# Context rows held partly twice on the partitions of a slot-attention and mixture-of-experts kernel

**Profile.** One profiled execution on the slowest core, in us unless ns is written; L12 is line 12 of the kernel. 1 busy time (PEld: TensorE's weight loads), 2 busy tenths in 40 slices (PEclk: granted clock), 3 DMA queues, 4 the chain that ended last, 5 costly groups with the idle time before them and its releaser, 6 DMA issues.

```text
span 246.0 us, 3881 instructions
## 1 busy us (share of the span) xinstructions
PE 232.2 (94%) x1168; PEld 183.6 (75%) x1168; DVE 198.8 (81%) x448; ACT 168.1 (68%) x310; POOL 109.1 (44%) x95
## 2 busy tenths in 40 slices
PE   6898899999999999999887999999999999999993
PEld 4677688888888888777555887788667886778871
DVE  7578667778787787998999997979989799785561
ACT  4774578777687776767767456776667776687760
POOL 5546343535534456022257630546424554345640
PEclk9999999999999999999999799999999999999999
DMA  6960000000000000000000000010000100001001
GB/s 175 325 176 4 0 0 4 0 0 0 0 0 0 0 3 3 0 0 0 3 0 0 0 1 4 0 43 0 3 0 0 43 0 0 0 1 44 3 0 43
DMA packets 7934, 5.39 MB, mean 22 GB/s; under 512 B 435, under 2 KB 7407, under 8 KB 7919
## 3 DMA queue, kind: packets, MB, share of 16 engines
q1 hardware_dynamic: 6687, 4.62, 6.6%
q10 hardware_dynamic: 1232, 0.59, 1.0%
HBM read 4.16 MB, written 1.05 MB: 21 GB/s over the span
## 4 chain that ended last, share of the span: by engine, by line
PE 47%; issue 19%; DVE 18%; POOL 10%; ACT 4%; POOLq 0%; DVEq 0%; ACTq 0%
PE bank L932 11%; PE bank L933 10%; PE bank L934 10%; POOL g_lo L334 8%; PE bank L984 4%; DVE work L915 4%; PE bank L1032 4%; PE bank L1017 3%; DVE xn_tok L576 2%; POOL ln_r L271 2%; ACT g_hi L496 1%; DVE zd L624 1%; PE bank L940 1%; DVE g_lo L842 1%; ACT work L520 1%
## 5 line engine op out<-in xcount | busy, mean ns | idle before, releaser
L334 POOL TENSOR_TENSOR g_lo<-work,g_hi 128x512 fp32r<-128x512 f32 x40 | 52.5, 1317 | 66.8 <-ACT g_hi L496 66.6
L496 ACT ACTIVATE g_hi<-work 128x512 fp32r<-128x512 f32 x72 | 45.3, 629 | 24.7 <-DVE work L915 24.0
L915 DVE TENSOR_TENSOR work<-work,bank 128x512 f32<-128x512 f32 x64 | 43.4, 681 | 12.8 <-ACT work L520 12.0
L520 ACT ACTIVATE work<-bank 128x512 f32<-128x512 f32 x72 | 42.0, 587 | 8.1 <-PE bank L934 7.9
L932 PE MATMUL bank<-g_lo,w_hi 128*128 128x512 f32 x72 | 30.3, 421 | 3.6 <-POOL g_lo L334 1.4
L932 PE MATMUL bank<-in_lo,w_hi 128*128 128x512 f32 (+1 forms) x72 | 30.0, 416 | 0.0
L934 PE MATMUL bank<-in_hi,w_hi 128*128 128x512 f32 (+1 forms) x72 | 28.9, 401 | 0.0
L933 PE MATMUL bank<-in_hi,w_lo 128*128 128x512 f32 (+1 forms) x72 | 28.8, 400 | 0.0
L934 PE MATMUL bank<-g_hi,w_hi 128*128 128x512 f32 x72 | 28.7, 398 | 0.0
L933 PE MATMUL bank<-g_hi,w_lo 128*128 128x512 f32 x72 | 28.7, 398 | 0.0
L842 DVE TENSOR_TENSOR g_lo<-work,g_hi 128x512 fp32r<-128x512 f32 x32 | 22.4, 700 | 3.7 <-ACT g_hi L496 3.4
(11 more groups left out here) (148 smaller groups left out, 543.2 us busy)
## 6 DMA issues: line engine op xcount, KB each, us to landing
x_tok<-in_x_dram SPq DMA_DIRECT2D x4, 256.0 KB, 5.0
w_ffn<-in_L_ffn_Wu_dram SPq DMA_DIRECT2D x1, 1024.0 KB, 7.7
out_dram<-h_t SPq DMA_DIRECT2D x4, 256.0 KB, 2.3
w_ffn<-in_L_ffn_W_dram SPq DMA_DIRECT2D x2, 128.0 KB, 6.6
gru_nat<-in_L_xattn_gru_wih_dram ACTq DMA_DIRECT2D x1, 192.0 KB, 4.2
gru_nat<-in_L_xattn_gru_whh_dram ACTq DMA_DIRECT2D x1, 192.0 KB, 4.6
ctx_tok<-in_ctx_dram SPq DMA_DIRECT2D x1, 154.0 KB
wk_nat<-in_L_xattn_Wk_dram ACTq DMA_DIRECT2D x1, 64.0 KB, 3.2
```

The lines of the kernel that those rows point to most:

```text
L334: nc.gpsimd.tensor_tensor(g_lo[:, f % HLR, :], gc[:, f % GR, :], g_hi[:, f % HLR, :].bitcast(fp32), ALU.subtract).then_inc(g_lo_ready, 1)
L496: nc.scalar.activation(g_hi[:, f % HLR, :], src[:, f % GR, :], ACT.Copy).then_inc(g_hi_ready, 1)
L520: nc.scalar.activation(g[:, f % GR, :], UP[f % UPR][:], ACT.Gelu).then_inc(gelu_done, 1)
L915: nc.vector.tensor_tensor(gc[:, f % GR, :], g[:, f % GR, :], CB[e % 2][:], ALU.mult).then_inc(scaled, 1)
```

**Starting point.**

| | us |
|---|---|
| median of 3 runs (lowest to highest) | 247.69 (247.38 to 249.33) |
| the profiled execution's own time | 247.77 |
| its span in the trace | 246.0 |
| TensorE matmul (PE) busy in the span | 232.2 (94%) |
| VectorE (DVE) busy | 198.8 (81%) |
| ScalarE (ACT) busy | 168.1 (68%) |
| GpSimd (POOL) busy | 109.1 (44%) |

**Computes.**

```python
def xattn(slots, P, Wq, Wk, Wv, wih, whh, bih, bhh, slot_w, input_w):
    Pn = rmsnorm(P, input_w)                        # P: 4 x 77 x 128 context rows
    k_proj, v_proj = Pn @ Wk.T, Pn @ Wv.T
    for _ in range(3):
        q_proj = rmsnorm(slots, slot_w) @ Wq.T      # slots: 4 x 512 x 128
        scores = einsum('bkd,bmd->bkm', q_proj, k_proj) * 128 ** -0.5
        attn = softmax(scores, axis=-2)             # over the slots
        attn = attn / (attn.sum(-1, keepdims=True) + 1e-6)
        updates = einsum('bkm,bmd->bkd', attn, v_proj)
        slots = gru_cell(updates, slots, wih, whh, bih, bhh)
    return slots

x = x + xattn(layernorm(x), ctx_1024, ...)
x = x + ffn(layernorm(x), ...)                      # 8 experts, top 2, and a shared one
```

**Patch.** Each batch's context rows now stand on all 128 partitions: rows 0 to 76 on partitions 0 to 76, and once more, rows 0 to 31 on partitions 77 to 108, rows 64 to 76 on 109 to 121; rows 32 to 63 of what is derived from them are written to partitions 96 to 127 of `vals_y` and `attn_y` by copies. `vals_x`/`attn_x` and `vals_y`/`attn_y` hold high and low parts such that two products over 128 rows add up to the three products over 77. The keys, scores, softmax and values are made for 128 rows in place of 77. Below is the core of the diff.

```diff
+    LOW1, LOW2, LOW3 = slice(0, 32), slice(32, 64), slice(64, M)
+    AGAIN1, AGAIN2, AGAIN3 = slice(M + 1, M + 33), slice(96, P), slice(M + 33, 2 * M - 31)
...
         def _(sp):
             sp.dma_start(x_tok[:, 0:NT, :], x_v[:, 0:NT, :]).then_inc(in_x[0], 16)
-            sp.dma_start(ctx_tok[:], ctx_in.rearrange("b m d -> m b d")).then_inc(in_ctx, 16)
+            ctx_v = ctx_in.rearrange("b m d -> m b d")
+            sp.wait_ge(ctx_cleared, 1)
+            sp.dma_start(ctx_tok[0:M], ctx_v).then_inc(in_ctx, 16)
+            sp.dma_start(ctx_tok[AGAIN1], ctx_v[LOW1]).then_inc(in_ctx, 16)
+            sp.dma_start(ctx_tok[AGAIN3], ctx_v[LOW3]).then_inc(in_ctx, 16)
...
-            nc.gpsimd.memset(vals_hi[:].bitcast(fp32), 0.0).then_inc(pads_zeroed, 1)
-            nc.gpsimd.memset(attn_hi.bitcast(fp32), 0.0).then_inc(pads_zeroed, 1)
+            nc.gpsimd.memset(attn_y.bitcast(fp32), 0.0).then_inc(pads_zeroed, 1)
...
-                nc.scalar.activation(vals_hi[0:M, b, :], VALS[b][0:M, 0:GATES], ACT.Copy,
+                nc.scalar.activation(vals_y[:, b, :], VALS[b][:, 0:GATES], ACT.Copy,
                                      scale=ctx_rms[:, b:b + 1]).then_inc(vals_hi_ready, 1)
+
+            def vals_top(b):
+
+                act.wait_ge(vals_moved, b + 1)
+                nc.scalar.activation(vals_x[0:M, b, :], vals_y[0:M, b, :].bitcast(fp32), ACT.Copy).then_inc(vals_set, 1)
...
-                    nc.scalar.activation(attn_hi[0:M, b % 2, :], attn[:], ACT.Copy).then_inc(attn_hi_ready, 1)
+                    nc.scalar.activation(attn_x[:, b % 2, :], attn[:], ACT.Copy).then_inc(attn_hi_ready, 1)
...
                                          accum_out=esum[:, p:p + 1]).then_inc(exp_ready, 1)
+                if on(0, STEPS - 1):
+                    if lo == 0:
+                        act.wait_ge(pads_zeroed, 1)
+                    nc.scalar.activation(attn_y[AGAIN2, b % 2, :], attn[LOW2, :], ACT.Copy).then_inc(attn_moved, 1)
                 if on(-2, STEPS - 3) and lo != -1:
                     high_half((b + 2) % B)
...
-            body(0, 0, 0, lambda: first_slots(3))
+
+            def last_slots():
+                for b in range(B):
+                    vals_top(b)
+                first_slots(3)
+
+            body(0, 0, 0, last_slots)
...
         def _(dve):
+            nc.vector.memset(ctx_tok[64:P], 0.0).then_inc(ctx_cleared, 1)
             nc.vector.memset(w_hi[:, 0:S].bitcast(fp32), 0.0).then_inc(idle_ready, 1)
...
-            nc.vector.memset(work[64:PAD, 4:6, :], 1.0).then_inc(one_row_set, 1)
...
-            nc.vector.memset(vals_lo[:].bitcast(fp32), 0.0).then_inc(vlo_zeroed, 1)
...
-                nc.vector.scalar_tensor_tensor(vals_lo[0:M, b, :], VALS[b][0:M, 0:GATES], ctx_rms[:, b:b + 1],
-                                               vals_hi[0:M, b, :].bitcast(fp32), ALU.mult, ALU.subtract).then_inc(vals_ready, 1)
+                nc.vector.scalar_tensor_tensor(vals_x[:, b, :], VALS[b][:, 0:GATES], ctx_rms[:, b:b + 1],
+                                               vals_y[:, b, :].bitcast(fp32), ALU.mult, ALU.subtract).then_inc(vals_ready, 1)
+
+            def vals_move(b):
+                dve.wait_ge(vals_ready, b + 1)
+                nc.vector.tensor_copy(vals_y[AGAIN2, b, :], vals_x[LOW2, b, :].bitcast(fp32)).then_inc(vals_moved, 1)
...
-                nc.vector.tensor_tensor(attn_lo[0:M, p, :], attn[:], attn_hi[0:M, p, :].bitcast(fp32),
+                nc.vector.tensor_tensor(attn_y[0:M, p, :], attn[0:M, :], attn_x[0:M, p, :].bitcast(fp32),
                                         ALU.subtract).then_inc(attn_split, 1)
...
-                    nc.vector.reciprocal(rsum[0:M, p:p + 1], esum[:, p:p + 1]).then_inc(rsum_ready, 1)
+                    nc.vector.reciprocal(rsum[:, p:p + 1], esum[:, p:p + 1])
+                    nc.vector.reciprocal(weigh[0:M, p:p + 1], esum[0:M, p:p + 1]).then_inc(rsum_ready, 1)
...
             def last_norm():
+                vals_move(2)
                 vals_low(3)
                 normalise(3, 1, 3, 2)
+                vals_move(3)
...
-                    last = nc.tensor.transpose(dst[0:M, j * P:(j + 1) * P], factors[:, j:j + 1].broadcast_to([P, M]),
+                    last = nc.tensor.transpose(dst[:, j * P:(j + 1) * P], factors[:, j:j + 1].broadcast_to([P, P]),
                                                ident[:])
...
-                    return split_mm(dst[:], vals_hi[:, b, cols_of], vals_lo[:, b, cols_of], attn_hi[:, b % 2, :],
-                                    attn_lo[:, b % 2, :], start=start)
+                    nc.tensor.matmul(dst[:], vals_x[:, b, cols_of], attn_x[:, b % 2, :], start=start, stop=False)
+                    return nc.tensor.matmul(dst[:], vals_y[:, b, cols_of], attn_y[:, b % 2, :], start=False, stop=True)
...
                 if on(0, STEPS - 1):
+                    if lo == 0:
+                        pe.wait_ge(vals_set, B)
+                    pe.wait_ge(attn_moved, k + 1)
                     pe.wait_ge(attn_split, k + 1)
                     context(RB, 0, False).then_inc(r_done, 1)
```

More of the change, by code:

```diff
@@ L78, in slot_attention_moe_kernel @@
         x_tok = sb("x_tok", [P, B * NT, D])
-        ctx_tok = sb("ctx_tok", [M, B, D])
+        ctx_tok = sb("ctx_tok", [P, B, D])
         wq_nat = sb("wq_nat", [P, D])
@@ L106, in slot_attention_moe_kernel @@
         whh_lo = sb("whh_lo", [P, GATES], f32r)
[L107 to L115, removed]
+        ctx_t = sb("ctx_t", [P, B * P])
+        ctx_ss = sb("ctx_ss", [P, B])
+        ctx_ms = sb("ctx_ms", [P, B])
+        ctx_rms = sb("ctx_rms", [P, B])
+        keys = sb("keys", [P, B * P])
+        keys_hi = sb("keys_hi", [P, B * P], f32r)
+        keys_lo = sb("keys_lo", [P, B * P], f32r)
+        vals_x = sb("vals_x", [P, B, GATES], f32r)
+        vals_y = sb("vals_y", [P, B, GATES], f32r)
         bn = sb("bn", [P, 2, NT, 6])
@@ L133, in slot_attention_moe_kernel @@
         inv_sum = sb("inv_sum", [P, NT])
[L134 to L143, removed]
+        rms_b = sb("rms_b", [P, S])
+        score = work[:, 2:4, :]
+        smax = sb("smax", [P, 2])
+        nmax = sb("nmax", [P, 2])
+        expo = work[:, 4:6, :]
+        esum = sb("esum", [P, 2])
+        rsum = sb("rsum", [P, 2])
+        weigh = sb("weigh", [PAD, 2])
+        attn = sb("attn", [P, S])
+        attn_x = g_hi[:, 0:2, :]
+        attn_y = g_lo[:, 0:2, :]
         tr = sb("tr", [P, S])
@@ L147, in slot_attention_moe_kernel @@
         rn = sb("rn", [P, S])
-        ctx_sq = rn[0:M, :]
+        ctx_sq = rn[:]
         pre = sb("pre", [P, S])
@@ L190, in slot_attention_moe_kernel @@
             "pads_zeroed ident_zeroed ident_ready mask_set mask_ready ones_ready powers_ready")
-        selsum_ready, sel_ready, cwrow_zeroed, one_row_set, eps_row_set = sems(
-            "selsum_ready sel_ready cwrow_zeroed one_row_set eps_row_set")
-        vlo_zeroed = sem("vlo_zeroed")
+        selsum_ready, sel_ready, cwrow_zeroed, ctx_cleared, eps_row_set = sems(
+            "selsum_ready sel_ready cwrow_zeroed ctx_cleared eps_row_set")
+        vals_moved, vals_set, attn_moved = sems("vals_moved vals_set attn_moved")
         idle_ready, cols_done, cols_copied, bias_sum, bias_ready = sems(
@@ L302, in _ @@
             pool.wait_ge(ctx_mean, 1)
-            nc.gpsimd.tensor_tensor(ctx_rms[:], ctx_ms[:], powers[0:M, 0:B], ALU.pow).then_inc(ctx_rstd, 1)
+            nc.gpsimd.tensor_tensor(ctx_rms[:], ctx_ms[:], powers[:, 0:B], ALU.pow).then_inc(ctx_rstd, 1)
             variance_to_rstd(2, 0)
@@ L306, in _ @@
             body(-1, (-1) % B, -1)
-            nc.gpsimd.memset(attn_lo.bitcast(fp32), 0.0).then_inc(pads_zeroed, 1)
             variance_to_rstd(3, 1)
@@ L356, in _ @@
             act.wait_ge(ctx_turned, 1)
-            nc.scalar.activation(ctx_t[:], bank[3][:, 0:B * M], ACT.Copy).then_inc(ctx_copied, 1)
+            nc.scalar.activation(ctx_t[:], bank[3][:], ACT.Copy).then_inc(ctx_copied, 1)
             def first_slots(b):
@@ L391, in body @@
                     act.wait_ge(attn_ready, k + 1)
-                    nc.scalar.activation(attn_hi[0:M, b % 2, :], attn[:], ACT.Copy).then_inc(attn_hi_ready, 1)
+                    nc.scalar.activation(attn_x[:, b % 2, :], attn[:], ACT.Copy).then_inc(attn_hi_ready, 1)
                 if on(-1, STEPS - 2):
                     p = (b + 1) % 2
-                    if lo == -1:
-                        act.wait_ge(one_row_set, 1)
                     act.wait_ge(nmax_ready, k + 2)
@@ L419, in body @@
                     act.wait_ge(rms_spread, k + 3)
-                    nc.scalar.activation(rms_b[:], RMSB[0:M, :], ACT.Copy).then_inc(rms_copied, 1)
+                    nc.scalar.activation(rms_b[:], RMSB[:], ACT.Copy).then_inc(rms_copied, 1)
                 if on(0, STEPS - 4):
@@ L424, in context_sums @@
             def context_sums():
-                act.wait_ge(in_ctx, 16)
+                act.wait_ge(in_ctx, 48)
                 for b in range(B):
```

(38 more changed lines are left out.)

**Forecast.** TensorE was taken to bound the attention steps; 247.7 us, less 4 us over nine full steps, plus 1.2 us at the start, gave 244.9 us. The forecast was 244.8 us, range 242.3 to 247.6.

**Effect.** The kernel now needs 0.78% more time.

| | before | changed |
|---|---|---|
| median of 20 runs each | 248.17 us | 250.93 us |
| lowest | 247.20 us | 249.09 us |
| ratio, 95% interval | | 1.0078 (1.0044 to 1.0111) |
| span in the first trace | 246.0 us | 252.4 us |

What follows compares the result with a forecast made beforehand.

Steps and rivals of the forecast that it cites:

- What bounds the steps: Attention steps: TensorE is the limit, busy throughout; three matmuls fewer, 0.23 us apart, take 0.70 us off a step.
- The wait for the scores: Each step: added ScalarE copy (0.5 to 0.6 us) delays GpSimd's low half; TensorE waits 0.25 us, gaining about 0.45 us.
- The loop of VectorE and ScalarE: Each step, ahead of the copy of the spread factors: second reciprocal adds about 0.1 us, with 0.41 us to spare.
- The start: Before and at step 0: value copies (0.8 us) on VectorE, wider keys and a clearing cost 1 to 1.5 us together.
- The last steps: Last two steps and the routing behind them: they hang on VectorE, so no gain was counted.
- The sum: Whole kernel: 247.7 - 4 + 1.2 = 244.9 us.
- The way to a slower kernel: Added copy and reciprocal make ScalarE and VectorE limit each step, nothing gained, start costs 2 us: 249.8 us.

Runs made afterwards that it cites:

- the changed kernel's second trace: Changed kernel run once more, unedited: traced span 247.7 us; median 252.11 us (4 runs) against 248.63 before, ratio 1.016 (1.0067 to 1.0252).

**Why the prediction was wrong.**

The main cause of the measured outcome (1.0078 times the time before, about 1.9 us) is that a step hardly became shorter: three matmuls fewer took it from 7.54 to 7.46 us, while the start, step 0 and the end together became 2.4 us longer. ScalarE's added copy of 32 rows of the weights stood inside the ring of waits that sets a step: exponential, copy, high half of the slots, GpSimd's low half, TensorE's scores, copy of the spread factors, next weights, next exponential. With the copy moved behind the high half, and nothing else changed, a step took 7.11 us; without the copy, the same 7.11 us; and a kernel without any of the added copies took 0.9862 times the time before (0.9766 to 0.9958).

- **What bounds the steps, and what a matmul costs.** The prediction took TensorE as the limit of the kernel before and 0.70 us of its work as lost. That was right: three products fewer in a step, at an unchanged 0.23 us apart. A price for more rows did not come into it, as the products before already ran over 128 partitions, 51 of them zero (the profile shows 128*128 for both kernels). The Trainium skill, "TensorE: Matmul & The Clock Gate", section "Why this matters for your kernels", says that a single product over 32 rows takes the same time as one over 128; no run here has a context product over fewer rows to compare.
- **The wait for the scores: the step that failed.** The prediction saw the path (copy, high half, GpSimd's low half, scores) and put TensorE's wait at 0.25 us a step, so that 0.45 us would be left. TensorE's work in a step is 7.54 - 0.70 = 6.84 us, so at 7.46 us it stood still for 0.62 us, and 0.08 us was left. Two things were mis-sized. The copy was put at 0.5 to 0.6 us, judged by the 0.62 us of the high half. Counted from the start of the exponential, the high half began at 0.82 us before (80.56 - 79.74) and at 1.59 us in the changed kernel (90.01 - 88.42), 0.77 us later: 0.65 us from the copy's start to that of the high half, and 0.12 us because the copy, unlike the high half before, does not start under the end of the read ahead of it. GpSimd's low half ended 3.08 us after the exponential's start before, was forecast at 3.31 and ended at 3.59 us (90.72 + 1.29 - 88.42). And the path was priced as one wait in a step, not as a ring. What is late there is late for the scores, the spread factors and the next exponential, so no later part of the step can make it up. An estimate from these numbers: with the low half at the forecast 3.31 the ring would have closed in 7.46 - 0.28 = 7.18 us, a gain of 0.36 and not 0.45 us; the other 0.28 us is the late low half. Over nine steps the forecast of 4 us became 0.73 us, which is 3.3 us of the 4.5 us between the forecast (2.8 us less) and the spans (1.7 us more).
- **The loop of VectorE and ScalarE.** The prediction gave it 0.41 us to spare, took 0.1 us of that for a second reciprocal, and still forecast a gain of 0.45 us: by its own figures this loop would have allowed 0.31. With the copy out of the way a step is 7.11 us, a gain of 0.43 us, and ScalarE's copy of the spread factors then starts 0.12 us before its z gate ends (85.06 against 84.50 + 0.68). So I estimate the room at 0.41 + 0.12 = 0.53 us, less 0.08 us for the reciprocal. This loop is the next limit, and that its true room comes near 0.45 us is luck. What the reciprocal costs was not tried alone.
- **The start.** Forecast 1 to 1.5 us longer, measured 0.80 us up to step 0 and 0.92 us in it, 1.72 us. The mechanism was right and the size low: without the copies of the values step 0 takes 8.24 us in place of 9.38, 1.14 us for what was put at 0.8 us. That kernel leaves out four copies on VectorE and also four on ScalarE that the prediction did not count; the two VectorE copies in the chain are booked at 0.35 us each, and the shares were not measured apart. The kernel before with the new load and wider keys alone was 1.2 us slower by its ratio.
- **The last steps.** The prediction counted nothing there, because they hang on VectorE. Nothing was gained, as it said. But in step 11 TensorE waits for ScalarE's z gate, not for VectorE, and the copy stands ahead of that: without the copy TensorE starts at 108.37 us and not at 108.83, 0.46 us earlier. That is most of the 0.64 us by which the rest of the kernel became longer; the remainder may be where the low clock fell among the experts, and is open.
- **The sum.** Its terms give 244.9 us, the forecast line says 244.8; nothing hangs on it.
- **The way to a slower kernel.** It was named, the loop of ScalarE and VectorE full and the start costing 2 us, with 249.8 us, and given 0.10 for over 1% slower. The outcome was close to it in size, but 0.8% is within the 1% that had a chance of 0.37. The ring that filled up was another, the one through GpSimd and TensorE.

**What to carry to other kernels.**

When the limiting engine loses work in a software pipeline, add up each ring of waits that closes from one step to the next, through all engines; the step falls only to the longest, and an operation added for the sake of the change counts in full in a ring that it stands in, unless something else there was late anyway (here 0.77 us on ScalarE became 0.51 us at the end of GpSimd's low half). Where an added operation has slack of its own, put it behind what others wait for: here the exchange of two operations on ScalarE was worth 0.33 us in each of nine steps, and brought the changed kernel level with the one before, no further (0.9972 times its time, 0.9921 to 1.0022). A copy of 32 partitions to other partitions cost as much here as one of 128 (0.63 us), so a saving on one engine that needs one per step on another has to be weighed against the whole operation.

**What the runs showed of the hardware.**

- ScalarE's copy of 32 partitions by 512 took 0.63 us, as much as one of 128 partitions (0.63 us for the high half). And it did not overlap what stood ahead of it: the high half starts 0.09 us before the end of the read of the exponential's sum in the kernel with the two exchanged (81.16, the read running from 81.06 for 0.19 us), the copy to partitions 96 to 127 starts 0.03 us after it in the changed kernel (89.36 against 89.14 + 0.19), and the high half after the copy 0.02 us after its end. The Trainium skill, "ScalarE: Activation LUTs", section "What ACT_TABLE_LOAD costs", gives an overlap of about 93 ns between ACTIVATEs that follow each other; the high half agrees, this copy does not, in any step from 36 to 101 us of the changed kernel's second trace (gaps of 0.02 to 0.03 us on both sides). Whether that comes of the move from partitions 32 to 63 to 96 to 127 was not tried.
- Kernels with the same program for their first 10 us had matmuls of two paces there: three idle ones took 0.94 us in one trace of the changed kernel and 1.63 us in that of the kernel without the value copies, with step 0 at 25.22 and 26.89 us. The column of the granted clock says 1.00 in both. The Trainium skill, "TensorE: Matmul & The Clock Gate", section "What's actually happening", says that the number of slow matmuls at a kernel's start varies from run to run.
- Where the granted clock was low between 20 and 40 us, step 0 paid for it: in the changed kernel it took 12.28 us at a clock of 0.66 (from 30 to 40 us) and 9.38 us at 1.00. In the kernel before, and in the second trace of the changed one, the low stretch lay after 120 us, among the experts.
